# Bias through TensorE in the test-time-training scan, with four smaller reorderings elsewhere in an eleven-stage network

### What does this kernel compute?

```python
x = L0_attn_x                                             # (8, 1024, 256)
x = _layernorm(x + _L0_attn_ref(x, ...), axis=-1)         # softmax attention, 16 heads of width 16
x = _layernorm(x + _L0_ffn_ref(x, ...), axis=-1)          # two layers: windowed attention, then a gated GELU
x = _layernorm(x + _L1_attn_ref(x, ...), axis=-1)         # down, SiLU, the scan below, up
x = _layernorm(x + _L1_ffn_ref(x, ...), axis=-1)          # a linear layer with a low-rank correction

# inside _L1_attn_ref: 2 heads of 128, 64 steps of 16 tokens each
def step(carry, inp):
    W1c, b1c = carry
    xq, xk, xv, et = inp
    Z1 = xk @ W1c + b1c
    grad = _ln_fused_l2_bwd(Z1, xv - xk, gw, gb)
    Attn = jnp.tril(xq @ jnp.swapaxes(xk, -1, -2))
    b1_bar = b1c - jnp.tril(et) @ grad
    Z1_bar = xq @ W1c - et * Attn @ grad + b1_bar
    last_eta = et[:, :, -1, :, None]
    W1n = W1c - jnp.swapaxes(last_eta * xk, -1, -2) @ grad
    b1n = b1c - (last_eta * grad).sum(-2, keepdims=True)
    return ((W1n, b1n), xq + _ln(Z1_bar, gw, gb))

def _ln_fused_l2_bwd(x, target, g, b, eps=1e-06):
    Dh = x.shape[-1]
    mu = x.mean(-1, keepdims=True)
    var = ((x - mu) ** 2).mean(-1, keepdims=True)
    std = jnp.sqrt(var + eps)
    xh = (x - mu) / std
    gy = (g * xh + b - target) * g
    return (Dh * gy - gy.sum(-1, keepdims=True) - xh * (gy * xh).sum(-1, keepdims=True)) / (Dh * std)
```

### What was edited?

Five edits. In `pj` the store runs three chunks behind the load on the queue instead of one. In `co` VectorE copies `co_o_ps` out ahead of units 1 and 17 of its row maxima, instead of 2 and 18. In `gf` GpSimd's bias addition waits until the chunk's normalised rows are written. In `ts` the bias enters `ts_k_ps` by a TensorE product with the identity, ahead of the products with the weights; VectorE's addition and the tile `z` are gone, the moments, the centring and the scaling read PSUM; and the alignment of one head now stands ahead of the moments of the other. TensorE's weight update moves from the end of `spend` to an item of its own, with the other head's bias product in between. Hunks that only renumber semaphore counts are cut.

```diff
@@ -181,7 +181,7 @@
                 if isinstance(t, int) and t == NC - 3:
                     after.first(sp)
 
-            pipelined(sp, NC, [(load, 0), (store, 1), (prepare_next, 0)], peel=4, unroll=4)
+            pipelined(sp, NC, [(load, 0), (store, 3), (prepare_next, 0)], peel=4, unroll=4)
 
         @blk.tensor
         def _(pe):
@@ -281,7 +281,7 @@
     HALF = UNITS // 2
     TURN_SHIFT_AT = 11
     SHIFT_POS = 4 * TURN_SHIFT_AT + 4
-    COPY_AT = (1, 9)
+    COPY_AT = (1, 17)
     INVERT_AT = (11, 15)
     V_CREDIT = 2 * TURNS + 4
     K2 = ROWS + SHIFT_ROWS
@@ -616,9 +616,9 @@
                 last = isinstance(t, int) and t == NI - 1
 
                 for n in range(UNITS):
-                    if n == 2 * COPY_AT[0] and not first:
+                    if n == COPY_AT[0] and not first:
                         copy_o(t - 1, 1)
-                    if n == 2 * COPY_AT[1]:
+                    if n == COPY_AT[1]:
                         copy_o(t, 0)
                     if n == 2 * INVERT_AT[0] and not first:
                         invert(t - 1, 1)
@@ -1576,6 +1576,7 @@
                 pool.tensor_tensor(rstd[:], var[:], power[:], ALU.pow).then_inc(rstd_done, 1)
 
             def add_bias(t, k, p):
+                pool.wait_ge(xn_done, t * TPC + 3 * TPC)
                 pool.wait_ge(x_in[p], k * 16 * X_LOADS + 16 * X_LOADS)
                 pool.wait_ge(added, t * 2 + 2)
                 if base is None:
@@ -2066,7 +2067,7 @@
 
 
 TTT_EPS = 1e-6
-OPS = 10
+OPS = 9
 
 
 def ttt_scan(nc, side, kq, rec, w_first, b_first_row, gain_row, tok_idx_row, inv_pos_row, same_seq, ident, z1):
@@ -2087,8 +2088,8 @@
     rc = [st.sb(f"rc{i}", [P, WHOLE]) for i in range(RING)]
     ws = [st.sb(f"ws{h}", [P, B, P]) for h in range(HC)]
     bs = [[st.sb(f"bs{i}{h}", [P, P]) for h in range(HC)] for i in range(2)]
-    z, zc, g2, gy, junk, gw, grad = ([st.sb(f"{s}{h}", [P, P]) for h in range(HC)]
-                                     for s in ("z", "zc", "g2", "gy", "junk", "gw", "grad"))
+    zc, g2, gy, junk, gw, grad = ([st.sb(f"{s}{h}", [P, P]) for h in range(HC)]
+                                     for s in ("zc", "g2", "gy", "junk", "gw", "grad"))
     stats = [st.sb(f"stats{h}", [P, 6]) for h in range(HC)]
     mv = [st.sb(f"mv{h}", [P, 2]) for h in range(HC)]
     var, rstd, s1, s2, rr, rate, mean1, q2 = (
@@ -2220,20 +2221,30 @@
                                skip_group_check=True)
             mm.then_inc(w_init, 1)
 
+            def bias(h):
+
+                def fn(u, k, p):
+                    if isinstance(u, int) and u == NS:
+                        return
+                    if not early(u, 1):
+                        pe.wait_ge(zc_done[h], u)
+                    if not early(u, 2):
+                        pe.wait_ge(b_done[h], u - 1)
+                    pe.matmul(k_ps[h][:], idf[:], bs[0 if early(u, 1) else 1 - p % 2][h][:], start=True, stop=False)
+                return fn
+
             def products(h):
 
                 def fn(u, k, p):
                     pe.wait_ge(kq_spread, u + 1)
                     pe.wait_ge(w_done[h], 4 if early(u, 1) else u * 4)
-                    if not early(u, 1):
-                        pe.wait_ge(d[h], u * OPS - OPS + 1)
                     last = isinstance(u, int) and u == NS
                     if not last:
                         for half in range(SQ):
                             for q in range(4):
                                 mm = pe.matmul(k_ps[h][32 * q:32 * q + 32, :],
                                                kqp[p % 2][:, h * 4 + q, half * 32:half * 32 + 32], ws[h][:, SQ * q + half],
-                                               start=(half == 0), stop=(early(u, 1) and half == SQ - 1))
+                                               start=False, stop=(early(u, 1) and half == SQ - 1))
                         if early(u, 1):
                             mm.then_inc(z_mm[h], 1)
                     if not early(u, 1):
@@ -2263,18 +2274,25 @@
                               start=False, stop=True)
                     mm = pe.matmul(q_ps[h][:, 1], spread[:], grad[h][:], start=True, stop=True)
                     mm.then_inc(c_mm[h], 1)
-                    if not last:
-                        pe.wait_ge(w_done[1 - h], t * 4 + (8 if h == 1 else 4))
-                        for a in range(SQ):
-                            for q in range(4):
-                                rows = slice(32 * q, 32 * q + 32)
-                                lo = REC + a * D + h * P
-                                mm = pe.matmul(w_ps[q][:, h, a], rc[p][rows, lo:lo + P], grad[h][rows],
-                                               start=False, stop=False, skip_group_check=True)
-                        mm.then_inc(w_mm[h], 1)
-                return fn
-
-            pipelined(pe, NU, [(spend(0), 2), (products(1), 1), (spend(1), 2), (products(0), 0)], peel=1, lead=LEAD, unroll=RING)
+                return fn
+
+            def update(h):
+
+                def fn(t, k, p):
+                    if outside(t) or (isinstance(t, int) and t == NS - 1):
+                        return
+                    pe.wait_ge(w_done[1 - h], t * 4 + (8 if h == 1 else 4))
+                    for a in range(SQ):
+                        for q in range(4):
+                            rows = slice(32 * q, 32 * q + 32)
+                            lo = REC + a * D + h * P
+                            mm = pe.matmul(w_ps[q][:, h, a], rc[p][rows, lo:lo + P], grad[h][rows],
+                                           start=False, stop=False, skip_group_check=True)
+                    mm.then_inc(w_mm[h], 1)
+                return fn
+
+            pipelined(pe, NU, [(spend(0), 2), (bias(1), 1), (update(0), 2), (products(1), 1), (spend(1), 2), (bias(0), 0),
+                               (update(1), 2), (products(0), 0)], peel=1, lead=LEAD, unroll=RING)
 
         @blk.scalar
         def _(act):
@@ -2310,8 +2328,8 @@
                 def fn(t, k, p):
                     if outside(t):
                         return
-                    act.wait_ge(d[h], t * OPS + 3)
-                    act.activation(zc[h][:], z[h][:], ACT.Identity, bias=mv[h][:, 0:1], scale=-1.0
+                    act.wait_ge(d[h], t * OPS + 4)
+                    act.activation(zc[h][:], k_ps[h][:], ACT.Identity, bias=mv[h][:, 0:1], scale=-1.0
                                    ).then_inc(zc_done[h], 1)
                 return fn
 
...
@@ -2396,36 +2414,27 @@
             ve.wait_ge(prep, 3)
             ve.tensor_scalar(spread[:], spread[:], idx[:, TM - 1:TM], None, ALU.mult).then_inc(prep, 1)
 
-            def add_b(h, t, k, p):
+            def moments(h, t, k, p):
                 ve.wait_ge(z_mm[h], t + 1)
-                if not early(t, 2):
-                    ve.wait_ge(b_done[h], t - 1)
-                if not early(t, 1):
-                    ve.wait_ge(d[h], t * OPS)
-                ve.sem_inc(passed, 1)
-                ve.tensor_tensor(z[h][:], k_ps[h][:], bs[0 if early(t, 1) else 1 - p % 2][h][:], ALU.add).then_inc(d[h], 1)
-
-            def moments(h, t, k, p):
+                ve.bn_stats(stats[h][:], k_ps[h][:]).then_inc(d[h], 1)
+
+            def gather(h, t, k, p):
                 ve.wait_ge(d[h], t * OPS + 1)
-                ve.bn_stats(stats[h][:], z[h][:]).then_inc(d[h], 1)
-
-            def gather(h, t, k, p):
-                ve.wait_ge(d[h], t * OPS + 2)
                 ve.sem_inc(passed, 1)
                 ve.bn_aggr(mv[h][:], stats[h][:]).then_inc(d[h], 1)
 
             def variance(h, t, k, p):
-                ve.wait_ge(d[h], t * OPS + 3)
+                ve.wait_ge(d[h], t * OPS + 2)
                 ve.tensor_scalar(var[h][:], mv[h][:, 1:2], TTT_EPS, None, ALU.add).then_inc(d[h], 1)
 
             def scaled(h, t, k, p):
-                ve.scalar_tensor_tensor(out=g2[h][:], in0=z[h][:], scalar=mv[h][:, 0:1], in1=gain2[:, h],
+                ve.scalar_tensor_tensor(out=g2[h][:], in0=k_ps[h][:], scalar=mv[h][:, 0:1], in1=gain2[:, h],
                                         op0=ALU.subtract, op1=ALU.mult).then_inc(d[h], 1)
 
             def error(h, t, k, p):
                 ve.wait_ge(rstd_done[h], t + 1)
                 ve.wait_ge(rec_in[p], k * 16 + 16)
-                ve.wait_ge(d[h], t * OPS + 5)
+                ve.wait_ge(d[h], t * OPS + 4)
                 ve.sem_inc(passed, 1)
                 ve.scalar_tensor_tensor(out=gy[h][:], in0=g2[h][:], scalar=rstd[h][:],
                                         in1=rc[p][:, h * P:(h + 1) * P], op0=ALU.mult, op1=ALU.add,
...
@@ -2466,12 +2475,12 @@
                 return fn
 
             ve.wait_ge(prep, 4)
-            pipelined(ve, NU, [(at(error, 1), 2), (at(add_b, 0), 1), (at(alignment, 1), 2), (at(moments, 0), 1),
-                               (at(factor, 1), 2), (at(gather, 0), 1), (at(variance, 0), 1), (at(direction, 1), 2),
```

(22 more changed lines are left out.)

### Where does the old version spend its time?

How to read it: one execution, slowest core, us unless ns; L and a number is a source line. 1 busy time by engine, 2 the same in 40 slices (tenths; PEclk the granted TensorE clock), 3 DMA queues, 4 the chain that set the end, 5 groups by cost and what they waited for, 6 DMA issues and landing times. The chain is left out here.

```text
span 5985.6 us, 121901 instructions
## 1 busy us (share of the span) xinstructions
PE 5562.1 (93%) x34096; PEld 3148.2 (53%) x34096; DVE 3972.4 (66%) x9514; ACT 3168.7 (53%) x7351; POOL 1930.7 (32%) x2159
## 2 busy tenths in 40 slices
PE   8899999999987999999999899999999989888677
PEld 5222222222224666666555566666655556666566
DVE  7788888888846666666333466766554535488787
ACT  2277777777772666666211266666511112277566
POOL 2000000000004666666111266666521200066454
PEclk9799999999998999999999999999999999999888
DMA  6655566565536001001211110010212137655322
GB/s 215 140 76 75 79 80 81 79 79 76 75 51 205 27 28 31 28 30 32 84 51 47 38 30 29 28 32 28 66 53 70 57 101 229 230 184 175 116 92 81
DMA packets 510992, 495.20 MB, mean 83 GB/s; under 512 B 110784, under 2 KB 415264, under 8 KB 510880
## 3 DMA queue, kind: packets, MB, share of 16 engines
q1 hardware_dynamic: 510880, 493.87, 34.9%
HBM read 323.98 MB, written 168.39 MB: 82 GB/s over the span
## 5 line engine op out<-in xcount | busy, mean ns | idle before, releaser
L581 DVE TENSOR_REDUCE co_neg_max<-co_row_ps 128x1 f32<-128x1024 f32 x1024 | 1218.4, 1216 | 246.4 <-PE co_row_ps L466 244.4
L541 ACT ACTIVATE co_probs<-co_col_ps 128x512 f32<-128x512 f32 x2048 | 1117.8, 598 | 420.1 <-PE co_col_ps L483 393.6
L483 PE MATMUL co_col_ps<-co_q,co_k 99*128 99x512 bf16 x2048 | 706.4, 382 | 9.4 <-ACT co_probs L541 6.6
L1223 POOL TENSOR_TENSOR wa_probs<-wa_probs,wa_recip 128x512 f32<-128x512 f32 x512 | 521.3, 1039 | 460.8 <-DVE wa_recip L1269 460.8
L466 PE MATMUL co_row_ps<-co_k,co_q 96*128 96x512 bf16 x2048 | 632.3, 391 | 13.1 <-DVE co_idb L575 6.3
L1257 DVE CUSTOM_DVE_ANT_0 wa_sim<-wa_s_ps,wa_mask 128x256 f32<-128x256 f32 x1024 | 375.5, 414 | 397.5 <-PE wa_s_ps L1088 363.1
L1149 ACT ACTIVATE wa_probs<-wa_sim,wa_low 128x256 f32<-128x256 f32 x1024 | 510.2, 500 | 194.6 <-DVE wa_low L1257 194.6
L494 PE MATMUL co_o_ps<-co_probs,co_v 128*32 128x512 f32 x4096 | 545.5, 604 | 58.2 <-DVE co_o_sb L606 54.8
L483 PEld LDWEIGHTS co_col_ps<-co_q,co_k 99*128 99x128 bf16 x2048 | 195.3, 96 | 656.3 <-ACT co_probs L541 430.9
L565 POOL COPY co_v<-co_dense 128x512 f32<-128x512 f32 x32 | 19.6, 613 | 1486.9 <-DMA co_dense<-values 1486.9
L1547 ACT ACTIVATE gf_ge<-gf_g_ps,gf_bias 128x512 f32<-128x512 f32 x160 | 109.9, 687 | 728.8 <-PE gf_g_ps L1512 728.8
(11 more groups left out here) (239 smaller groups left out, 10048.4 us busy)
## 6 DMA issues: line engine op xcount, KB each, us to landing
co_q<-qk_parts SPq DMA_DIRECT2D x384, 128.0 KB, 9.0
co_k<-qk_parts SPq DMA_DIRECT2D x384, 128.0 KB, 11.8
ts_rc<-rec SPq DMA_DIRECT2D x63, 641.0 KB, 4.2
qk_parts<-pj_split SPq DMA_DIRECT2D x48, 512.0 KB, 4.2
rec<-tp_recs SPq DMA_DIRECT2D x16, 1028.0 KB, 5.6
wa_xr<-x SPq DMA_DIRECT2D x128, 128.0 KB, 2.0
x<-wa_out SPq DMA_DIRECT2D x128, 128.0 KB, 1.9
gf_x<-x SPq DMA_DIRECT2D x64, 256.0 KB, 3.3
```

The costliest lines, as they stand in the source:

```text
L483: pe.matmul(col_ps[pos % 3][:], k2[p][0:K2, h, kt * P:(kt + 1) * P], q2[p][0:K2, h, qc * CH:(qc + 1) * CH], start=True, stop=True).then_in ...
L541: act.activation(probs[m % 4][:, h], col_ps[place(m, h) % 3][:], ACT.Exp, scale=float(EA) ** -0.5).then_inc(col_read, 1)
L581: ve.tensor_reduce(neg_max[p][:, u:u + 1], row_ps[u % 2][:].rearrange("r a n -> r (a n)"), AXX, ALU.max, negate=True).then_inc(maxed, 1)
L1223: pool.tensor_tensor(part, part, recip[:, 2 * g:2 * g + 2].rearrange("r (h e) -> r h e", e=1).to_broadcast([P, 2, 2 * WIN]), ALU.mult).the ...
```

### How fast was the old version?

| | before |
|---|---|
| median of 3 runs (lowest to highest) | 5993.71 us (5991.75 to 6004.23) |
| the profiled execution's own time | 5987.42 us |
| span of its profile | 5985.6 us |
| busy PE / DVE / ACT / POOL over the span | 93% / 66% / 53% / 32% |
| mean granted TensorE clock, of full speed | 0.968 |
| 0 to 200 us (`pj`): PE / DVE busy, DMA share | 171.81 / 143.07 us, 0.70 |
| 200 to 1800 us (`co`): PE / DVE / ACT busy | 1509.23 / 1279.65 / 1119.33 us |
| 2800 to 3300 us (mostly `gf0`): PE / DVE / POOL busy | 488.65 / 188.25 / 82.89 us |
| 5300 to 5500 us (in `ts`): PE / DVE / ACT / POOL busy | 170.68 / 165.90 / 142.35 / 133.79 us |

### Faster or slower?

New time over old: 0.982, so faster.

The changed kernel takes 5887.47 us (median of 4 runs, 5886.58 to 5888.03) where the kernel before takes 5992.82 us: a ratio of 0.982, 95% interval 0.9803 to 0.9837. The profiled spans are 5883.7 and 5985.6 us, 101.9 us apart.

The account below looks back on a forecast made before the run. TensorE was taken to set the pace in the attention, busy 1509 of 1600 us. Attention -44, projection -10, feed-forward 0 and scan -8 sum to -62 us, giving 5932 us, range 5888 to 5970 us in 8 cases of 10.

Parts of the forecast that it names:

- the strongest doubt: In the scan GpSimd's delayed bias holds TensorE 45 us longer while attention gives back only 30: 6009 us; slower had 0.05.

### Why was the prediction wrong?

The main cause of the outcome, 105 us less, is that TensorE no longer waits for VectorE in two stages. 57.9 us come from copying the attention's output sums out one row maximum earlier: with that alone put back, the attention took 58.3 us longer and the kernel 5940.85 us instead of 5887.47 us. 36.1 us come from GpSimd's wait in the second feed-forward stage: with that alone taken out, the kernel took 5924.57 us, 37.1 us more. The earlier loads in the projection give 14.0 us by the traces of before and after (no run put them back alone), and the scan, from which the change has its name, costs 3.8 us. The forecast was 5932 us, by -44, -10, 0 and -8 us for attention, projection, feed-forward and scan; measured were -57.9, -14.0, -36.1 and +3.8 us. Of the 43 us between the forecast gain of 62 us and the measured one, the feed-forward term alone is 36 us.

- **Attention: the mechanism right, the size too small.** The step said that nearly all of TensorE's wait of 54.8 us would come off, and deducted 10 us because the copy would push the row maxima against TensorE's next products. That deduction was wrong. TensorE waited 4.7 us for row maxima with the copy early and with the copy late. VectorE has room to make up for the push: ahead of row maxima it still sat idle for 187.6 us, waiting for TensorE's scores (244.4 us before). The stage is 3 us shorter than the waits alone explain, and these are in TensorE's own busy time: the same 8226 products took 1504.27 us with the waits and 1501.05 us without.
- **Feed-forward: the step that failed.** The prediction held that a later bias addition on GpSimd "only moves work that TensorE does not wait for", and put 0 us. TensorE does not wait for the addition, true, but for VectorE's normalisation, and the addition holds that up. An operation of 0.41 us took up to 2.51 us, about as long as one addition on GpSimd (2.35 to 2.40 us); the four of a chunk took 5.44 us beside two additions, 3.18 us beside one, and 1.39 us alone. TensorE reached its transposes 1.32 us too early for 5.44 us, and could hide 3.18 us. That is why the second stage, with two additions, was slow and the first, with one, was not. One execution in which the first stage's addition was made twice shows it: that stage became 41.2 us longer, with the very waits of the second. The page on SBUF of the Trainium skill ("SBUF — State Buffer", section "SBUF: two separate sides") says that VectorE and GpSimd share a pair of ports as an exclusive lock: if a VectorE operation uses that pair (in a mode that takes both of its ports, or with two inputs in SBUF), whichever of the two starts first has it for the whole instruction, and the other fully blocks. The 2.51 us in place of 0.41 us agree with that; the mode of the operation is not in the trace. What gave it away ahead of the result was in the trace: one line, same shape, with a median of 408 ns and a maximum of 2510 ns, and a line of TensorE's waits for it of 21.9 us (2.3 us of them in the first chunk, and still there after the change).
- **And the clock on top of it.** Of the 36.1 us, 27.8 us are the waits (1.85 us in each of 15 chunks) and 8.3 us TensorE's clock, granted at 0.95 to 0.97 over that stage's last 230 us before and at 1.00 after. Twenty products right behind a wait took 6.26 us instead of 4.58 us. In the stage with the doubled addition, the clock's part was about 15 us. Here a wait on TensorE cost more than its own length.
- **Projection: right.** Loads that no longer stand behind stores on the queue took the wait for input from 27.0 to 9.5 us, and 9.5 us is the first load. Of the 18 us that this could give, 14.0 came; TensorE now waits 4.7 us more behind its own value products.
- **Scan: the forces right, the balance wrong.** The prediction saw that VectorE loses 0.29 us and its wait, that the update slips by half a microsecond behind the bias, and that TensorE has about as much slack; it drew from this a gain of 0.06 us a half-step, and 0.03 us were lost. The slack on TensorE was there (it was busy for 315.19 of 370 us before and for 351.57 of 372 us after, so that it stood idle for 0.45 and 0.17 us of a half-step), but the slip goes on behind it: the update releases 1.20 us of copies of the weights on ScalarE, in that queue the centring stands behind the copies, and VectorE's alignment waits for the centring (81.2 us in 372 us; that wait did not appear in the list of before). So the product's wait for the bias closed a loop over four engines. Two runs show it: with the bias made earlier on GpSimd the scan took 364.0 us, with the centring put ahead of the copies 364.1 us, in place of 392.7 us. Either took away waits at both places. The new order on VectorE is not what makes room for this: with the order alone, and the addition kept on VectorE, the scan took 386.5 us, hardly less than the 388.9 us of before. Whether the two reorderings would gain without the product was not run.

The range, 5888 to 5970 us, missed by half a microsecond on the side of the gain: the strongest doubt was spent on the scan turning slower, and none on the term set at 0.

### What carries over to other kernels?

Before a term is set to 0 because "nobody waits for it", look at what runs beside it: a line whose maximum is several times its median, on VectorE beside GpSimd, is a price. Moving one of the two removes it, and gains time where somebody waits for that line: here the later GpSimd addition was worth 36.1 us in the second stage and nothing in the first, where the price was hidden. It has to land beside work for which nobody waits, as here beside the writing of the output. When work moves from one engine to another, follow its delay through the fixed order of every queue behind it, back to where it began; in a loop like this scan's, slack on one engine did not absorb the delay. And if the engine that sets the pace waits for a buffer that has been ready to be emptied for a while, that wait can be had by reordering the emptier's queue, if the emptier has idle time: here all 54.8 us came.

### What did the runs show of the hardware that was not expected?

VectorE's normalisation, from SBUF to SBUF, lasted until a GpSimd addition that began before it, or within 0.01 us of it, was over: up to 2.51 us instead of 0.41 us. In a series beside two additions each addition caught one of the four (2.37, 2.50, 0.40 and 0.40 us in one chunk). The alignment, with two inputs in SBUF, took 0.56 to 0.59 us in the kernel before, where it began just behind a GpSimd addition, and 0.29 us where it came first. VectorE's gated product, which reads one input from PSUM, took 0.75 us beside GpSimd's addition and 0.75 us without it. It also goes the other way: in the run with the order alone, GpSimd's bias (L2379) took 0.56 to 0.58 us when the alignment had just begun on VectorE, and 0.45 us in the half-steps of before in which it came first.

TensorE's clock fell in a stage in which TensorE was busy for 94% of the time, with waits of 1.32 and 0.53 us in every 32.38 us; nine intervals with the same waits had gone by at full clock. In four passes through a stage with these waits, in three runs, 1, 5, 8 and 9 of the intervals between turns were at the lower clock. What decides at which chunk it falls stays open.
